# Tanh in f32 and its low part for all features of a stage at once, in a GRU followed by a Runge-Kutta scan

## The chip, the cores and the metric

The kernel runs on the 8 cores of one Trainium2 chip. Each core takes 8 of the 64 sequences of the batch through all 64 time steps; the cores do not exchange anything. The metric is the device time of the slowest core in microseconds (us).

## What is computed

Two recurrences run over the same 64 steps, each with a residual sum. The first is a GRU cell of 512 features, the second one a step of a coupled FitzHugh-Nagumo system by the classical Runge-Kutta rule, driven by the output of the first:

```python
# GRU, for each step
r = sigmoid(i_r + h_r);  z = sigmoid(i_z + h_z);  n = tanh(i_n + r * h_n)
h = (1 - z) * n + z * h
x = x + h
# Runge-Kutta, for each step: the derivative is taken four times
dq = q - q**3 / 3 - p + drive + tanh(q) @ coupling.T + bias
dp = EPSILON * (q + ALPHA - BETA * p)
q_next = q + DT / 6 * (dq1 + 2 * dq2 + 2 * dq3 + dq4)      # clipped, as p_next is
out = x + q_next
```

`i_*` and `h_*` are products of the input and of the state with 512 x 1536 weights; `coupling` is 512 x 512.

## The kernel before

Features lie on the 128 partitions in `KC = 4` blocks, the 8 sequences in the columns, so that a state is 128 x 32 numbers. All engines' programs are written out by hand, each in its own order, and meet at semaphores; nothing reorders them. Arithmetic is f32, but products run in f16 with weights and states split into a high and a low f16 part.

A step has four **stages**, one for each derivative. For a stage `n` (numbered through all steps; stage 0 to 3 of a step is `n % 4`):

- ScalarE (`tanh`, lines 446 and 447) takes tanh of the new q twice for each of two **halves** of the features (`HALVES`, two blocks each, 128 x 16): once as f16 into the high columns of `mov`, and once as f32 into `t32`.
- VectorE (`low_tanh`, line 707) subtracts the f16 value from the f32 one and writes the low part into other columns of `mov`. A half's subtraction waits for `t32_done`.
- TensorE (`stage`, line 289) multiplies by the coupling matrix into `cur`, in two passes of 16 matmuls: the first with the low weights `cpl_lo`, which reads the high part of tanh alone and waits for `th_done` half by half, the second with the high weights `cpl_hi`, which reads high and low part. In the second pass the first four matmuls read half 0, the next four half 1; these eight end the first half of the output, the last eight the second.
- VectorE then forms the next q from that sum in two steps for each half: `part` from the low columns and `base`, q from the high columns and `part` (`add_low` and `next_q`). Besides it makes the cubic term (`square` writes `sq`, `cubic` writes `v`, `add_base` writes `base`), sums of the Runge-Kutta rule (`lin`), and the gates of the GRU of the next step. GpSimd makes other sums of two tensors (`zs`, `lin`, `rhn`, `npre`, `hmn`, the residuals `x` and `y`), and ScalarE scaled copies and the gates' functions.

Between the stages TensorE has the next step's GRU products to do: 32 matmuls into `rn_b` behind stage 3, 32 into `rn_b` behind stage 0, 32 into `z_b` behind stage 1. Behind stage 2 there is nothing, except in the middle of the run, where a few input products for the second half of the sequence (`x_b`, `late_input_row`) are put there. The new h is made behind the q of stage 2 and passed to GpSimd for the residual `x`, to ScalarE for `hmov`.

The order of VectorE is written out in a loop over the steps, stage by stage: in stage 0 the subtraction of half 0 comes ahead of `sq`, that of half 1 between `sq` and `v`; in stages 1 to 3 the order is `sq`, half 0, `v`, half 1.

Of the kernel before, what the change touches and what calls it, by code (L numbers as in the profile page):

```python
# [9 lines left out]
ALU = mybir.AluOpType  # L10
# [39 lines left out]
def gru_fhn(nc, x, cond, w_ih, w_hh, vecs_in, coupling, out):  # L50
# [54 lines left out]
    with ctx:  # L105
# [75 lines left out]
        def flat(t):  # L181
            return t[:, :, :].rearrange("p k b -> p (k b)")
# [42 lines left out]
        def _(pe):  # L225
# [56 lines left out]
            def stage(n, turned=0):  # L282

                banks, t = cur[(n + turned) % 2], mov[(n + turned) % 2]

                def product(wp, m, mh, k, cols, start=False):
                    i = m - HALVES[mh][0]
                    slot = banks[mh][:, i * SLOT:(i + 1) * SLOT]
                    return nc.tensor.matmul(slot[:, cols], wp[:, k, m * P:(m + 1) * P], t[:, k, cols],  # L289
                                            start=start, stop=False, skip_group_check=True)  # L290


                for kh, (k0, k1) in enumerate(HALVES):
                    pe.wait_ge(th_done, 2 * n + kh + 1)
                    for mh, (m0, m1) in enumerate(HALVES):
                        for m in range(m0, m1):
                            for k in range(k0, k1):
                                product(cpl[1], m, mh, k, WITH_LOW_WEIGHTS, start=m == m0 and k == 0)

                for mh, (m0, m1) in enumerate(HALVES):  # L300
                    for kh, (k0, k1) in enumerate(HALVES):
                        if mh == 0:
                            pe.wait_ge(tl_done, 2 * n + kh + 1)
                        for m in range(m0, m1):
                            for k in range(k0, k1):
                                last = product(cpl[0], m, mh, k, WITH_HIGH_WEIGHTS)
                    last.then_inc(cur_sum, 1)
# [40 lines left out]
            def forget(h_count, stages):  # L348

                if h_count:  # L350
                    pe.sem_inc(hlo_done, -h_count)
                pe.sem_inc(th_done, -2 * stages)
                pe.sem_inc(tl_done, -2 * stages)

# [33 lines left out]
        def _(act):  # L390
# [47 lines left out]
            def tanh(n):  # L438
# [4 lines left out]
                for hf, (k0, k1) in enumerate(HALVES):  # L443
                    if n > 0:
                        act.wait_ge(q_done, 2 * (n - 1) + hf + 1)
                    nc.scalar.activation(mov[n % 2][:, k0:k1, HI], src[:, k0:k1, :], ACT.Tanh).then_inc(th_done, 1)  # L446
                    nc.scalar.activation(t32[:, k0:k1, :], src[:, k0:k1, :], ACT.Tanh).then_inc(t32_done, 1)  # L447

            def next_p_term(t, i, src):
                scaled(zterm[i], src, PN[i]).then_inc(zterm_done, 1)  # L450
# [174 lines left out]
        def _(dve):  # L625
# [75 lines left out]
                    dve.wait_ge(lin_done[s], (s + 1) * t + i)  # L701
                    axpy(lin[s], q[i - 1], term(s, i), lin[s]).then_inc(lin_done[s], 1)

            def low_tanh(n, hf):
                k0, k1 = HALVES[hf]
                dve.wait_ge(t32_done, 2 * n + hf + 1)
                nc.vector.tensor_tensor(mov[n % 2][:, k0:k1, LO], t32[:, k0:k1, :], mov[n % 2][:, k0:k1, HI],  # L707
                                        ALU.subtract).then_inc(tl_done, 1)

            def clip_q(t):  # L710

# [95 lines left out]
            for t in range(T):  # L807
# [2 lines left out]

                if t > 0:
                    clip_q(t)
                low_tanh(n, 0)
                square(n)
                low_tanh(n, 1)
                cubic(n)
                add_base(t, 0)
                add_term(t, 1, 0)
# [4 lines left out]
                add_term(t, 1, 1)  # L823

                square(n + 1)
                low_tanh(n + 1, 0)
                cubic(n + 1)
                low_tanh(n + 1, 1)
                add_base(t, 1)
                if more:  # L830
                    if t + 1 == HALF_T:
# [10 lines left out]
                add_term(t, 2, 2)  # L842

                square(n + 2)
                low_tanh(n + 2, 0)
                cubic(n + 2)
                low_tanh(n + 2, 1)
                if t + 1 == STEPS:
                    dve.wait_ge(gi_done, 7)
                if more:  # L850
# [12 lines left out]
                if more:  # L863
                    new_h(t + 1)
                square(n + 3)
                low_tanh(n + 3, 0)
                cubic(n + 3)
                low_tanh(n + 3, 1)
                if t + 2 < T:
                    low_h(t + 2)  # L870
                add_base(t, 3)
# [45 lines left out]
```

## Time and profile before

| | us |
|---|---|
| median of 3 runs | 462.65 (461.83 to 463.31) |
| the profiled execution | 462.28 |
| its span on the slowest core, first to last instruction | 460.4 |
| TensorE matmul busy | 409.7 (89%) |
| VectorE busy | 430.3 (93%) |
| ScalarE busy | 294.7 (64%) |
| GpSimd busy | 221.5 (48%) |

In the profile PE is TensorE, DVE VectorE, ACT ScalarE, POOL GpSimd; L289 is line 289 of the kernel. Instructions of one engine overlap: one takes about 0.2 us from start to end, but the next can start 0.1 us later (TensorE: 0.18 and 0.025 us), so that busy shares are no measure of how much more an engine could do. A line of the timeline with x2 or x16 is a run of equal instructions, with the start of the first and the time to the end of the last.

### The profile page before, as it was taken

What the parts mean: (1) busy time and instruction counts of PE and PEld (TensorE: products, weight loads), DVE (VectorE), ACT (ScalarE), POOL (GpSimd) and SP (SyncE); (2) the same over time, 40 slices, a digit from 0 to 9 for tenths busy, and PEclk for the clock granted to TensorE, in tenths of its full rate; (3) what the DMA queues carried; (4) which work ended last, traced back from release to release, by engine and by line L of the source; (5) the groups of instructions that cost most, each with busy time, mean ns of one, the idle gap of its engine ahead of it and who ended that gap; (6) DMA issues with size and microseconds to landing.
All of it is one profiled execution on the core that took longest, in us unless ns stands there. A gap on an engine that the chain in (4) does not pass through costs nothing.

```text
span 460.4 us, 37349 instructions; the slowest of 8 cores (457.9 to 460.4 us)
## 1 busy us (share of the span) xinstructions
PE 409.7 (89%) x14672; PEld 397.2 (86%) x14672; DVE 430.3 (93%) x3429; ACT 294.7 (64%) x2043; POOL 221.5 (48%) x914
## 2 busy tenths in 40 slices
PE   0797898999999999999999889988898889988894
PEld 0697888999999999999998888988898888988894
DVE  2868999999999999999999999999999999999996
ACT  3786656666666666666666666666666666666663
POOL 0004665554455445544554555554554555555552
PEclk9998799999999999999999999999999999999996
DMA  6980000000000000000000000000000000000000
GB/s 150 327 258 4 6 6 0 6 14 1 2 1 13 1 1 1 1 14 1 1 1 17 2 1 1 1 14 1 1 1 12 1 1 1 1 14 1 1 1 14
DMA packets 5839, 10.27 MB, mean 22 GB/s; under 512 B 896, under 2 KB 1920, under 8 KB 5760
## 3 DMA queue, kind: packets, MB, share of 16 engines
q1 hardware_dynamic: 5760, 9.47, 6.9%
q14 instruction: 60, 0.49, 0.3%
q8 instruction: 19, 0.31, 0.3%
HBM read 8.42 MB, written 1.05 MB: 21 GB/s over the span
## 4 chain that ended last, share of the span: by engine, by line
PE 79%; DVE 7%; ACT 4%; SPq 3%; issue 3%; DMA 3%; POOL 0%; POOLq 0%; DVEq 0%
PE cur L289 45%; PE rn_b L265 11%; PE rn_b L263 11%; PE z_b L265 6%; PE z_b L263 5%; SPq L215 3%; ACT mov L446 3%; PE x_b L231 3%; DMA whh_raw<-in_w_hh 3%; DVE part L627 2%; DVE q L627 2%; DVE lin L627 1%; DVE mov L707 1%; ACT gi L406 0%; DVE w L627 0%
## 5 line engine op out<-in xcount | busy, mean ns | idle before, releaser
L289 PE MATMUL cur<-mov,cpl_lo 128*128 128x32 f16 x4096 | 143.1, 177 | 31.9 <-ACT mov L446 30.5
L289 PEld LDWEIGHTS cur<-mov,cpl_lo 128*128 128x128 f16 x4096 | 122.4, 96 | 39.9 <-ACT mov L446 37.9
L289 PE MATMUL cur<-mov,cpl_hi 128*128 128x32 f16 x4096 | 146.5, 177 | 1.2 <-DVE mov L707 1.2
L289 PEld LDWEIGHTS cur<-mov,cpl_hi 128*128 128x128 f16 x4096 | 125.2, 96 | 2.0 <-DVE mov L707 1.7
L263 PE MATMUL rn_b<-hmov,whh_lo 128*128 128x32 f16 x2048 | 118.5, 177 | 0.0
L265 PE MATMUL rn_b<-hmov,whh_hi 128*128 128x32 f16 x2048 | 118.5, 176 | 0.0
L446 ACT ACTIVATE mov<-q 128x16 f16<-128x16 f32 x384 | 79.6, 207 | 52.2 <-DVE q L627 52.2
L263 PEld LDWEIGHTS rn_b<-hmov,whh_lo 128*128 128x128 f16 x2048 | 108.4, 96 | 0.0
L265 PEld LDWEIGHTS rn_b<-hmov,whh_hi 128*128 128x128 f16 x2048 | 108.2, 95 | 0.0
L707 DVE TENSOR_TENSOR mov<-t,mov 128x16 f16<-128x16 f32 x512 | 91.2, 178 | 5.7
L627 DVE SCALAR_TENSOR_TENSOR part<-cur,base 128x16 f32<-128x16 f32 x512 | 86.4, 174 | 4.0 <-PE cur L289 1.0
L531 POOL TENSOR_TENSOR zs<-zs,zterm 128x32 f32<-128x32 f32 x192 | 48.3, 252 | 65.1 <-ACT zterm L395 65.0
L447 ACT ACTIVATE t<-q 128x16 f32<-128x16 f32 x384 | 76.6, 199 | 0.0
L263 PE MATMUL z_b<-hmov,whh_lo 128*128 128x32 f16 x1024 | 59.6, 177 | 0.6 <-issue 0.6
L446 ACT ACTIVATE mov<-qraw 128x16 f16<-128x16 f32 x128 | 26.6, 208 | 51.7 <-DVE qraw L627 51.7
L265 PE MATMUL z_b<-hmov,whh_hi 128*128 128x32 f16 x1024 | 59.6, 177 | 0.0
L627 DVE SCALAR_TENSOR_TENSOR q<-cur,part 128x16 f32<-128x16 f32 x384 | 58.8, 169 | 0.0
L263 PEld LDWEIGHTS z_b<-hmov,whh_lo 128*128 128x128 f16 x1024 | 54.4, 96 | 0.7 <-issue 0.7
L265 PEld LDWEIGHTS z_b<-hmov,whh_hi 128*128 128x128 f16 x1024 | 54.3, 96 | 0.0
L531 POOL TENSOR_TENSOR lin<-lin,lin_term 128x32 f32<-128x32 f32 x192 | 47.9, 250 | 9.7 <-DVE hn L627 0.4
L627 DVE SCALAR_TENSOR_TENSOR v<-sq,q 128x32 f32<-128x32 f32 x256 | 51.3, 200 | 0.0
L721 DVE TENSOR_TENSOR sq<-q 128x32 f32<-128x32 f32 x256 | 50.8, 198 | 0.0
(80 smaller groups left out, 808.2 us busy)
## 6 DMA issues: line engine op xcount, KB each, us to landing
wih_raw<-in_w_ih SPq DMA_DIRECT2D x12, 256.0 KB, 8.5
whh_raw<-in_w_hh SPq DMA_DIRECT2D x12, 256.0 KB, 9.7
xr<-in_x SPq DMA_DIRECT2D x2, 512.0 KB, 9.8
cpl_raw<-in_coupling SPq DMA_DIRECT2D x4, 256.0 KB, 11.8
out<-y SPq DMA_DIRECT2D x8, 128.0 KB, 2.1
vecs<-in_vecs SPq DMA_DIRECT2D x1, 14.0 KB, 2.1
h<-in_cond SPq DMA_DIRECT2D x1, 16.0 KB, 6.9
```

What stands on the lines that cost most here:

```text
L215: sp.dma_start(to[:, k, gate_features(gate)], source[k * P:(k + 1) * P, gate_features(gate)]).then_inc(arrived[gate][k], 16)
L231: last = nc.tensor.matmul(out_cols, wp, xp, start=start and k == e == 0, stop=False, skip_group_check=True)
L263: nc.tensor.matmul(slot[:, WITH_LOW_WEIGHTS], whh[1][:, k, m * P:(m + 1) * P], hmov[:, k, WITH_LOW_WEIGHTS], start=first and i == k == 0, ...
L265: last = nc.tensor.matmul(slot[:, WITH_HIGH_WEIGHTS], whh[0][:, k, m * P:(m + 1) * P], hmov[:, k, WITH_HIGH_WEIGHTS], start=False, stop=Fa ...
L289: return nc.tensor.matmul(slot[:, cols], wp[:, k, m * P:(m + 1) * P], t[:, k, cols], start=start, stop=False, skip_group_check=True)
L446: nc.scalar.activation(mov[n % 2][:, k0:k1, HI], src[:, k0:k1, :], ACT.Tanh).then_inc(th_done, 1)
L447: nc.scalar.activation(t32[:, k0:k1, :], src[:, k0:k1, :], ACT.Tanh).then_inc(t32_done, 1)
L531: return nc.gpsimd.tensor_tensor(flat(o), flat(a), flat(b), op)
L627: return nc.vector.scalar_tensor_tensor(out=o, in0=a, scalar=k, in1=b, op0=op0, op1=op1)
L707: nc.vector.tensor_tensor(mov[n % 2][:, k0:k1, LO], t32[:, k0:k1, :], mov[n % 2][:, k0:k1, HI], ALU.subtract).then_inc(tl_done, 1)
L721: nc.vector.tensor_tensor(flat(sq), flat(q[s]), flat(q[s]), ALU.mult).then_inc(sq_done, 1)
```

## The change

The f32 tanh is one instruction for both halves, behind the two f16 ones. The subtraction is one instruction for both halves; in stage 0 it stands between `sq` and `v`, in stages 1 to 3 behind `v`. TensorE's second pass waits for it once, ahead of its first matmul, in place of once for each half. `t32_done` and `tl_done` count one for each stage. The f16 tanh, the first pass and the matmuls stay as they were.

```diff
@@ stage (TensorE)
                 for mh, (m0, m1) in enumerate(HALVES):
                     for kh, (k0, k1) in enumerate(HALVES):
-                        if mh == 0:
-                            pe.wait_ge(tl_done, 2 * n + kh + 1)
+                        if mh == kh == 0:
+                            pe.wait_ge(tl_done, n + 1)
@@ tanh (ScalarE)
                     nc.scalar.activation(mov[n % 2][:, k0:k1, HI], src[:, k0:k1, :], ACT.Tanh).then_inc(th_done, 1)
-                    nc.scalar.activation(t32[:, k0:k1, :], src[:, k0:k1, :], ACT.Tanh).then_inc(t32_done, 1)
+                nc.scalar.activation(flat(t32), flat(src), ACT.Tanh).then_inc(t32_done, 1)
@@ low_tanh (VectorE)
-            def low_tanh(n, hf):
-                k0, k1 = HALVES[hf]
-                dve.wait_ge(t32_done, 2 * n + hf + 1)
-                nc.vector.tensor_tensor(mov[n % 2][:, k0:k1, LO], t32[:, k0:k1, :], mov[n % 2][:, k0:k1, HI],
-                                        ALU.subtract).then_inc(tl_done, 1)
+            def low_tanh(n):
+                dve.wait_ge(t32_done, n + 1)
+                nc.vector.tensor_tensor(mov[n % 2][:, :, LO], t32[:, :, :], mov[n % 2][:, :, HI], ALU.subtract).then_inc(tl_done, 1)
@@ VectorE's order, stage 0
-                low_tanh(n, 0)
                 square(n)
-                low_tanh(n, 1)
+                low_tanh(n)
                 cubic(n)
...
@@ VectorE's order, stage 3 (stages 1 and 2 alike)
                 square(n + 3)
-                low_tanh(n + 3, 0)
                 cubic(n + 3)
-                low_tanh(n + 3, 1)
+                low_tanh(n + 3)
```

How the instructions stand in a row, at the three places that matter. VectorE in stage 3, from the new h to E, before (`mov<-t,mov` is the subtraction):

```order
L680 TENSOR_TENSOR h<-zd,n_gate 128x32 [waits x1_done,zd_done]
L721 TENSOR_TENSOR sq<-q 128x32 [waits q_done]
L707 TENSOR_TENSOR mov<-t,mov 128x2x8 [waits t32_done]
L627 SCALAR_TENSOR_TENSOR v<-sq,q 128x32 [waits sq_done]
L707 TENSOR_TENSOR mov<-t,mov 128x2x8 [waits t32_done]
L627 SCALAR_TENSOR_TENSOR hmov<-h,hmov 128x4x8 [waits hhi_done]
L627 SCALAR_TENSOR_TENSOR base<-v,lin 128x32 [waits lin4_done,v_done]
```

The same place now:

```order
L680 TENSOR_TENSOR h<-zd,n_gate 128x32 [waits x1_done,zd_done]
L719 TENSOR_TENSOR sq<-q 128x32 [waits q_done]
L627 SCALAR_TENSOR_TENSOR v<-sq,q 128x32 [waits sq_done]
L706 TENSOR_TENSOR mov<-t,mov 128x4x8 [waits t32_done]
L627 SCALAR_TENSOR_TENSOR hmov<-h,hmov 128x4x8 [waits hhi_done]
L627 SCALAR_TENSOR_TENSOR base<-v,lin 128x32 [waits lin4_done,v_done]
```

The subtraction of half 0 has gone from its place ahead of `v`; the one that is left, of all 32 columns, stands behind it.

TensorE in the second pass of a stage (the first line is the end of the first pass, the last two the product that follows), with - and + for what goes and comes:

```order
 L289 MATMUL cur<-mov,cpl_lo 128x32 x7
 L289 MATMUL cur<-mov,cpl_hi 128x32 [waits tl_done]
-L289 MATMUL cur<-mov,cpl_hi 128x32 x3
-L289 MATMUL cur<-mov,cpl_hi 128x32 [waits tl_done]
-L289 MATMUL cur<-mov,cpl_hi 128x32 x11
+L289 MATMUL cur<-mov,cpl_hi 128x32 x15
 L263 MATMUL rn_b<-hmov,whh_lo 128x32 [waits hlo_done]
 L265 MATMUL rn_b<-hmov,whh_hi 128x32
```

The second wait, ahead of the fifth matmul, is gone, and all 16 stand behind the first.

ScalarE at the tanh of stage 1, and the scaled copies behind it, before:

```order
L446 ACTIVATE mov<-q 128x2x8 [waits q_done]
L447 ACTIVATE t<-q 128x16
L446 ACTIVATE mov<-q 128x2x8 [waits q_done]
L447 ACTIVATE t<-q 128x16
L395 ACTIVATE zterm<-q 128x32
```

And now:

```order
L446 ACTIVATE mov<-q 128x2x8 [waits q_done] x2
L447 ACTIVATE t<-q 128x32
L395 ACTIVATE zterm<-q 128x32
```

The two f16 tanh now follow each other, and the f32 tanh of both halves comes third.

## Rows read from the trace of the kernel before

**Rows 1.** The page, parts 1 and 4: busy us per engine; chain, shares by engine.
```profile
PE 409.7 (89%) x14672; PEld 397.2 (86%) x14672; DVE 430.3 (93%) x3429; ACT 294.7 (64%) x2043; POOL 221.5 (48%) x914
...
PE 79%; DVE 7%; ACT 4%; SPq 3%; issue 3%; DMA 3%; POOL 0%; POOLq 0%; DVEq 0%
```

**Rows 2.** Waits in 36:86, 86:232 and 232:451 us: total us, times, longest.
```profile
PE cur L289 <- ACT mov L446: 4.2, 7, 0.6
...
PE cur L289 <- ACT mov L446: 4.5, 11, 0.4
...
PE cur L289 <- ACT mov L446: 19.4, 33, 0.6
```

**Rows 3.** Groups by line, whole span: busy us, mean ns of one, idle before.
```profile
L432 ACT ACTIVATE n_gate<-npre 128x32 f32<-128x32 f32 x64 | 14.3, 224 | 0.8 <-POOL npre L579 0.8
```

**Rows 4.** Timeline, stage 3 at 300.4 us: start us, us taken, engine, line, operation.
```profile
300.48 0.17 DVE L627 SCALAR_TENSOR_TENSOR q<-cur,part 128x16 f32<-128x16 f32 x1
300.50 0.22 ACT L446 ACTIVATE mov<-q 128x16 f16<-128x16 f32 x1 [0.21 <-DVE q L627]
...
300.62 0.20 ACT L447 ACTIVATE t<-q 128x16 f32<-128x16 f32 x1
300.71 0.18 DVE L721 TENSOR_TENSOR sq<-q 128x32 f32<-128x32 f32 x1
300.73 0.20 ACT L446 ACTIVATE mov<-q 128x16 f16<-128x16 f32 x1
...
300.77 0.58 PE L289 MATMUL cur<-mov,cpl_lo 128*128 128x32 f16 x16 [0.60 <-ACT mov L446]
...
300.86 0.18 DVE L707 TENSOR_TENSOR mov<-t,mov 128x16 f16<-128x16 f32 x1
300.87 0.28 POOL L544 TENSOR_TENSOR x<-xr,h 128x32 f32<-128x32 f32 x1 [0.78 <-DVE h L680]
...
300.95 0.25 DVE L627 SCALAR_TENSOR_TENSOR v<-sq,q 128x32 f32<-128x32 f32 x1
...
301.12 0.16 DVE L707 TENSOR_TENSOR mov<-t,mov 128x16 f16<-128x16 f32 x1
...
301.20 0.60 PE L289 MATMUL cur<-mov,cpl_hi 128*128 128x32 f16 x16
301.21 0.18 DVE L627 SCALAR_TENSOR_TENSOR hmov<-h,hmov 128x32 f16<-128x32 f32 x1
301.31 0.18 DVE L627 SCALAR_TENSOR_TENSOR base<-v,lin 128x32 f32<-128x32 f32 x1
301.35 0.25 POOL L531 TENSOR_TENSOR zs<-zs,zterm 128x32 f32<-128x32 f32 x1 [0.20 <-ACT zterm L395]
301.41 0.24 DVE L627 SCALAR_TENSOR_TENSOR E<-x,drive_bias 128x32 f32<-128x32 f32 x1
...
301.65 0.18 PE L263 MATMUL rn_b<-hmov,whh_lo 128*128 128x32 f16 x1
```

**Rows 5.** Timeline, stage 1 of a later step, at 342.5 us.
```profile
342.49 0.29 DVE L627 SCALAR_TENSOR_TENSOR q<-cur,part 128x16 f32<-128x16 f32 x2
...
343.01 0.55 PE L289 MATMUL cur<-mov,cpl_lo 128*128 128x32 f16 x16
343.41 0.56 PE L289 MATMUL cur<-mov,cpl_hi 128*128 128x32 f16 x16
```

**Rows 6.** Timeline, stage 0 of that later step, at 341 us.
```profile
341.18 0.20 ACT L447 ACTIVATE t<-qraw 128x16 f32<-128x16 f32 x1
...
341.44 0.26 POOL L569 TENSOR_TENSOR y<-x,q 128x32 f32<-128x32 f32 x1 [0.92 <-DVE q L713]
...
341.52 0.23 DVE L721 TENSOR_TENSOR sq<-q 128x32 f32<-128x32 f32 x1
...
341.78 0.58 PE L289 MATMUL cur<-mov,cpl_hi 128*128 128x32 f16 x16
...
342.21 0.18 PE L263 MATMUL rn_b<-hmov,whh_lo 128*128 128x32 f16 x1
```

More of the change, by code:

```diff
@@ L352, in forget @@
                 pe.sem_inc(th_done, -2 * stages)
-                pe.sem_inc(tl_done, -2 * stages)
+                pe.sem_inc(tl_done, -stages)
             def to_third(n, turned):
@@ L825, in _ @@
                 square(n + 1)
-                low_tanh(n + 1, 0)
                 cubic(n + 1)
-                low_tanh(n + 1, 1)
+                low_tanh(n + 1)
                 add_base(t, 1)
@@ L844, in _ @@
                 square(n + 2)
-                low_tanh(n + 2, 0)
                 cubic(n + 2)
-                low_tanh(n + 2, 1)
+                low_tanh(n + 2)
                 if t + 1 == STEPS:
```

## The prediction

> **What bounds the kernel now.** I read the chain that ended last first, then who waits for whom, then the timeline of one step. The chain is four fifths TensorE [rows 1]: matmuls follow each other without a break, and work of another engine stands in a step's chain at one place only. That place is between the stages 2 and 3 of a step, where no other product is left to fill in: TensorE waits for the tanh of the new q. The waits tell how often [rows 2]: 7 times in the first steps (0.6 us each), 11 times at up to 0.4 us in the middle, 33 times at 0.6 us later. With the middle steps that are not on that list (late input rows fill the gap whole) and the last step the 64 steps divide into 40 with a full gap, 11 with a part of it covered, 12 with none, and the last. So a change pays or costs where TensorE waits, or would begin to. I look at each of the four stages of a step: when its second pass (the high weights) could begin by TensorE, and when the low part of tanh is there.
>
> **Removed and added.** ScalarE: 512 f32 tanh of 16 columns become 256 of 32. One of 32 takes 0.22 us, by the tanh of the candidate [rows 3], one of 16 takes 0.20 [rows 4]. VectorE: 512 subtractions become 256. TensorE loses the second wait on tl_done, but the one that is left covers all features: 16 matmuls of the second pass now stand behind it, where the first 4 needed only half 0. Nothing is added to a DMA queue, SP or GpSimd. Both engines that get shorter have slack almost everywhere, so the removed instructions by themselves are costed at nothing; what counts is the time at which the low part is whole. Three links are the same in each stage: ScalarE's end to TensorE's start is 0.05 us (the tanh ends at 300.72, its matmul starts at 300.77), which I take for VectorE to TensorE too; to VectorE or ScalarE it is 0.03 to 0.04 (t ends at 300.82, its subtraction starts at 300.86); 16 matmuls take 0.40 us without a wait [rows 5]; and a phase that starts on a wait runs 0.01 to 0.03 longer (0.43 in [rows 4], part of it a second wait).
>
> **Stage 3, behind the gap [rows 4].** The first pass starts at 300.77, the second at 301.20, and rn_b follows at 301.65: 0.45 us for 16 matmuls, so about 0.05 are lost already, on the low part of half 1 that ends at 301.28. Half 0 was there at 301.04, and its 4 matmuls hid some of that. In the new order sq, v, low for both. v cannot start before sq ends at 300.89, and GpSimd's x has started at 300.87. The trace shows what that means: v ends at 301.20, x at 301.15; E ends at 301.65, GpSimd's zs at 301.60; in [rows 6] sq ends at 341.75, GpSimd's y at 341.70. Each of these VectorE instructions took 0.23 to 0.25 us instead of the usual 0.18, and each ended 0.05 us after the GpSimd instruction that had begun before it. So v ends 0.05 after x in the new kernel too. x itself took 0.28 with the old subtraction of half 0 begun 0.01 before it; zs took 0.25. With no such neighbour x should end at 301.12, v at 301.17. The subtraction of 32 columns ends 0.10 behind v (the distance of the ends of hmov and base, both of 32 columns), 301.27. TensorE starts its second pass at 301.32 and ends it at 301.72 to 301.75 against 301.65: a cost of 0.07 to 0.10, I take **0.09**. If x keeps its 0.28 it is 0.11. If v were not held at all, ScalarE would set the time: half 1 of q is there at 300.65, its f16 tanh can start at 300.68 by that 0.03, now that no f32 tanh stands before it, the f32 tanh 0.12 later (as mov and t at 300.50 and 300.62), which ends at 301.02; a subtraction from 301.05 to 301.24 puts the second pass at 301.29 and its end at about 301.70: 0.05. These are the bounds: 0.05 and 0.11.
> By the Trainium skill, SBUF — State Buffer, section "Who interferes with whom", a VectorE instruction with two inputs in SBUF and a GpSimd instruction that reads SBUF exclude each other, and the one that starts first keeps the port to its end. The three pairs of rows agree with it; by it the term is 0.09, without it 0.05.
> The earlier f16 tanh of half 1 shortens the first pass by up to 0.03 (0.43 to 0.40), but the second still waits for the low part, so this gives nothing. Behind the subtraction on VectorE stand hmov, base and E; hmov's low part, for which the next products wait, ends at about 301.37 instead of 301.39. part waits for TensorE's sum and shifts with it. The 0.09 thus pass whole to the next stage.
>
> **Stage 0 [rows 6].** The f16 tanh of half 1 takes the slot at 341.18 at the earliest, where an f32 tanh stands now; the f32 tanh for both halves follows 0.12 later and ends after 341.51. The subtraction then finds y running (341.44 to 341.70), so it ends at 341.75 by the same 0.05, and TensorE can start at 341.80 where it would be ready at 341.78. It loses 0.02 and a little for starting on a wait, but no longer the 0.03 which the second wait costs today (341.78 to 342.21 is 0.43). Net 0.00 to 0.01; I take **0.01**. Were the subtraction not held by y, the 0.03 would go: a gain of 0.02 to 0.03, the lower bound.
>
> **Stages 1 and 2 [rows 5].** q's second half ends at 342.78 (342.49 and 0.29); f16 tanh of half 1 from 342.81, the f32 one 0.11 to 0.12 later and 0.22 long: it ends at 343.14 to 343.15. The subtraction begins at 343.17 to 343.18 and takes 0.18 to 0.19, and 0.05 more brings TensorE to 343.40 to 343.42. TensorE is ready at 343.41. Today nothing is lost here. So 0.00, or 0.01 plus what a start on a wait costs, up to 0.03; I take **0.02** for each of the two stages, whose distances from sum to sum are the same.
>
> **Sum.** Full gap: 40 x (0.09 + 0.01 + 2 x 0.02) = 5.6 us. Part covered: TensorE starts about 0.2 later there (waits of 0.4 instead of 0.6), its second pass not before 301.35 by the clock of rows 4, when the low part is nearly there: 11 x (0.01 + 0.05) = 0.7. Covered: 12 x 0.05 = 0.6. Last step, some 0.1. Together 7.0. The profiled execution took 462.28 us, of which 460.4 are its span and 1.9 lie around it and do not change: 462.28 + 7.0 = **469.3**. The profiled time is 0.37 below the median of the runs, 462.65, which the range covers.
>
> **Rivals.**
> (a) *GpSimd does not hold up v and the subtractions.* Then stage 3 costs 0.05, stage 0 gains 0.02, and 1 and 2 cost nothing: 40 x 0.05 - 63 x 0.02 = 0.7, or 463.0. For it: the rows show ends of instructions, not what they wait for. Against it: three pairs in two windows end 0.05 apart.
> (b) *The low part comes later still in stage 2.* GpSimd has a sum of the gates running there, and v, now ahead of the subtraction, can be held by it; with another 0.05 in that stage, 63 x 0.05 = 3.2 more: 472.5. For it: the order puts v first in stages 1 to 3. Against it: fewer instructions on ScalarE ahead of GpSimd's sums let these start earlier too.
> (c) *Faster: VectorE's instruction stream is what sets the step.* It is busy 93% of the span [rows 1]. Each removed subtraction frees a slot of 0.09 us (from 300.86 to v's start at 300.95); 256 of them are 23 us, which would give 439. It decides if part, the first instruction of VectorE on a finished sum, starts when VectorE comes free and not when TensorE is done. Against it: the chain has 7% VectorE and 79% TensorE [rows 1], and in stages 0 and 1 no gap lies behind the sums at all.
> The Trainium skill, VectorE: DVE Perf Modes, section "Rules for kernel authors", advises to minimise the count of VectorE instructions rather than the semaphores; by that rule alone the change pays, and this rival is what it would give. The trace speaks against it here, by the chain's shares.
>
> **How the numbers follow.** Forecast 0.75, (a) 0.08, (b) 0.12, (c) 0.05. About 0.3%, 1.4 us, is what a measurement tells from no change: (a) falls within it, (c) is faster, the rest slower: 0.87 slower, 0.08 same, 0.05 faster. The forecast's own low end takes 0.07 and 0.01 for stages 3 and 0 and nothing for 1 and 2: 40 x 0.08 + 23 x 0.01 = 3.4, 465.7. Its high end takes 0.11, 0.01 and twice 0.03: 40 x 0.18 + 23 x 0.07 = 8.8, 471.1. The range reaches from 465.7 some way into (b), to 472.0.
>
> **What would show it.** In the new trace VectorE's subtraction of stage 3 ends about 0.50 us behind the start of the first pass, and TensorE's second pass starts 0.05 after it, with a wait on VectorE of some 0.1 us in 40 steps; v ends 0.05 after x, and x takes 0.25. In stage 0 the subtraction ends 0.05 after y. In stages 1 and 2 the second pass starts no more than 0.03 late. The gap from the end of stage 2 to stage 3 stays 0.6. If the step shrinks at the gap, or part starts earlier behind the sums, (c) is right; if v ends before x, (a).

## The result: 2.4% slower, and more than forecast

| | before | after |
|---|---|---|
| median of 4 runs each, us | 462.37 (461.83 to 463.31) | 473.57 (473.15 to 474.19) |
| ratio to the kernel before | | 1.0241 (95% interval 1.0219 to 1.0263) |
| profiled execution, us | 462.28 | 473.28 |
| its span on the slowest core, us | 460.4 | 471.5 |

The forecast was 469.3 with a range of 465.7 to 472.0. The sign and the place were right; the loss is 11.2 us where 7.0 were added up, and 473.57 lies above the range.

**The profile after.** Of the page, busy time and the chain that ended last, the answer to [rows 1]:

```profile
PE 421.1 (89%) x14672; PEld 404.3 (86%) x14672; DVE 422.0 (90%) x3173; ACT 283.9 (60%) x1787; POOL 222.8 (47%) x914
...
PE 79%; DVE 7%; SPq 3%; ACT 3%; issue 3%; DMA 2%; POOL 0%; POOLq 0%; DVEq 0%
```

VectorE and ScalarE have 256 instructions less each and 8 and 11 us less to do, and the chain still belongs to TensorE. Who waits for whom, in 86 to 236 and in 236 to 462 us (us in all, times, longest), the answer to [rows 2]:

```profile
PE cur L289 <- ACT mov L446: 3.5, 11, 0.3
...
PE cur L289 <- ACT mov L446: 19.5, 33, 0.8
```

The wait at the gap between the stages 2 and 3 is hardly changed: 33 times and 19.5 us where it was 19.4, 11 times and 3.5 us where it was 4.5 [rows 2]. The loss is not there. It is in what follows the gap. Stage 3 of a usual step (step 45), the answer to [rows 4]:

```profile
347.03 0.57 PE L289 MATMUL cur<-mov,cpl_lo 128*128 128x32 f16 x16 [0.60 <-ACT mov L446]
347.07 0.21 ACT L447 ACTIVATE t<-q 128x32 f32<-128x32 f32 x1
347.13 0.25 POOL L544 TENSOR_TENSOR x<-xr,h 128x32 f32<-128x32 f32 x1 [0.89 <-DVE h L680]
...
347.19 0.24 DVE L627 SCALAR_TENSOR_TENSOR v<-sq,q 128x32 f32<-128x32 f32 x1
...
347.35 0.18 DVE L706 TENSOR_TENSOR mov<-t,mov 128x32 f16<-128x32 f32 x1
347.46 0.18 DVE L627 SCALAR_TENSOR_TENSOR hmov<-h,hmov 128x32 f16<-128x32 f32 x1
347.56 0.18 DVE L627 SCALAR_TENSOR_TENSOR base<-v,lin 128x32 f32<-128x32 f32 x1
...
347.59 0.57 PE L289 MATMUL cur<-mov,cpl_hi 128*128 128x32 f16 x16
```

The chain of the prediction can be read off: x takes 0.25 and ends at 347.38, v is held to 347.43, the subtraction ends at 347.53, the second pass starts at 347.59, that is 0.56 behind the first; in [rows 4] it was 0.43. The 0.13 us that TensorE loses are not in the list of waits, since the last matmul of the first pass runs until 347.60; the starts of the two passes show them. Stage 0 of the same step, the answer to [rows 6], and stage 1, the answer to [rows 5]:

```profile
348.81 0.55 PE L289 MATMUL cur<-mov,cpl_lo 128*128 128x32 f16 x16
...
348.87 0.26 POOL L569 TENSOR_TENSOR y<-x,q 128x32 f32<-128x32 f32 x1 [1.02 <-DVE q L711]
...
348.98 0.20 DVE L706 TENSOR_TENSOR mov<-t,mov 128x32 f16<-128x32 f32 x1
...
349.24 0.57 PE L289 MATMUL cur<-mov,cpl_hi 128*128 128x32 f16 x16
...
350.38 0.21 ACT L447 ACTIVATE t<-q 128x32 f32<-128x32 f32 x1
...
350.46 0.55 PE L289 MATMUL cur<-mov,cpl_lo 128*128 128x32 f16 x16
...
350.63 0.19 DVE L706 TENSOR_TENSOR mov<-t,mov 128x32 f16<-128x32 f32 x1
...
350.88 0.57 PE L289 MATMUL cur<-mov,cpl_hi 128*128 128x32 f16 x16
```

In stage 0 the subtraction ends at 349.18, 0.05 behind y, and the second pass starts at 349.24. In stage 1 it starts 0.42 behind the first where it was 0.40.

**Where the 11 us are.** One instruction of VectorE, the clip of q, runs once in each step. First and last start of it over the same steps, before in the first block and after in the second: in each block the first row spans 24 steps, with the late input rows in the gap, and the second row the 33 steps that follow.

```profile
L713 DVE TENSOR_SCALAR q<-qraw x25: 180/182/183, 86.1 to 244.0; 128x32 f32<-128x32 f32 x25
L713 DVE TENSOR_SCALAR q<-qraw x34: 181/182/183, 244.0 to 457.8; 128x32 f32<-128x32 f32 x34
```
```profile
L711 DVE TENSOR_SCALAR q<-qraw x25: 172/181/183, 86.5 to 247.7; 128x32 f32<-128x32 f32 x25
L711 DVE TENSOR_SCALAR q<-qraw x34: 180/181/182, 247.7 to 468.8; 128x32 f32<-128x32 f32 x34
```

| stretch | before | after | more | by the prediction's sum |
|---|---|---|---|---|
| to the first of these rows | 86.1 | 86.5 | 0.4 | 7 x 0.14 = 1.0 |
| 24 steps, gap covered or partly | 157.9 | 161.2 | 3.3 | 11 x 0.06 + 12 x 0.05 = 1.3 |
| 33 steps, full gap | 213.8 | 221.1 | 7.3 | 33 x 0.14 = 4.6 |
| behind the last | 2.6 | 2.7 | 0.1 | 0.1 |

A mean of 7.3 / 33 = 0.22 us hides two things. The usual step of the 33 went from 6.47 to 6.65 us, 0.18; over 33 steps that is 5.9. The other 1.4 sit in single steps of 6.77 to 6.96 us, which the kernel before hardly has; with steps counted from stage 3 to stage 3, as from here on, the steps 33, 35, 39, 42, 44, 52, 56 and 61 are such on each of the eight cores. Of the usual step, stage by stage (from the first pass of a stage to that of the next, medians of steps 34 to 59 of the two traces):

| stage | before | after | more | forecast |
|---|---|---|---|---|
| 3 | 1.681 | 1.775 | 0.094 | 0.09 |
| 0 | 1.630 | 1.650 | 0.020 | 0.01 |
| 1 | 1.604 | 1.640 | 0.036 | 0.02 |
| 2 | 1.555 | 1.586 | 0.031 | 0.02 |

So there were three questions for the chip: is the chain of stage 3 what the prediction says; which of the merged instructions gives what; and where do the single long steps come from.

### The profile page after: what moved, and what is told of

The parts are those of the page before. It is cut to its first block, busy times and chain, and to the rows that moved or that the text cites. A ratio compares the mean times of both kernels' runs of the same rounds, so it can differ in the third digit from the quotient of the medians.

```text
span 471.5 us, 36837 instructions; the slowest of 8 cores (469.3 to 471.5 us)
## 1 busy us (share of the span) xinstructions
PE 421.1 (89%) x14672; PEld 404.3 (86%) x14672; DVE 422.0 (90%) x3173; ACT 283.9 (60%) x1787; POOL 222.8 (47%) x914
## 4 chain that ended last, share of the span: by engine, by line
PE 79%; DVE 7%; SPq 3%; ACT 3%; issue 3%; DMA 2%; POOL 0%; POOLq 0%; DVEq 0%
PE cur L289 46%; PE rn_b L265 10%; PE rn_b L263 10%; PE z_b L263 5%; PE z_b L265 5%; SPq L215 3%; PE x_b L231 3%; ACT mov L446 2%; DVE part L627 2%; DMA whh_raw<-in_w_hh 2%; DVE q L627 2%; DVE lin L627 1%; DVE sq L719 1%; DVE w L627 0%; ACT gi L406 0%
## 5 line engine op out<-in xcount | busy, mean ns | idle before, releaser
L289 PEld LDWEIGHTS cur<-mov,cpl_hi 128*128 128x128 f16 x4096 | 120.2, 96 | 7.0 <-DVE mov L706 2.7
L446 ACT ACTIVATE mov<-q 128x16 f16<-128x16 f32 x384 | 69.6, 216 | 71.4 <-DVE q L627 71.3
L446 ACT ACTIVATE mov<-qraw 128x16 f16<-128x16 f32 x128 | 22.0, 216 | 56.5 <-DVE qraw L627 56.5
L706 DVE TENSOR_TENSOR mov<-t,mov 128x32 f16<-128x32 f32 x256 | 49.1, 192 | 0.0
L569 POOL TENSOR_TENSOR y<-x,q 128x32 f32<-128x32 f32 x64 | 16.8, 262 | 62.9 <-DVE q L711 62.9
```

What stands on the lines that cost most here:

```text
L569: nc.gpsimd.tensor_tensor(y_cols(t), x1[t % 2][:, :, :], q[0][:, :, :], ALU.add).then_inc(y_done, 1)
L706: nc.vector.tensor_tensor(mov[n % 2][:, :, LO], t32[:, :, :], mov[n % 2][:, :, HI], ALU.subtract).then_inc(tl_done, 1)
```

## Experiments: the parts of the change

All runs are compared with runs of the kernel before on the same chip; "over before" is the difference of the two medians.

**One wait for both halves, the rest as before.**

```diff
-                        if mh == 0:
-                            pe.wait_ge(tl_done, 2 * n + kh + 1)
+                        if mh == kh == 0:
+                            pe.wait_ge(tl_done, 2 * n + 2)
```

> The kernel before, with halves on ScalarE and VectorE as they were, but TensorE waits for both low parts ahead of the first matmul of the second pass. It separates the wait from the merged instructions. Theory A (TensorE's start on the later half is the cost, and the merged instructions give part of it back by being ready earlier): the low part of half 1 ends at 0.51 us behind the first pass of stage 3, so the pass starts at 0.57 and ends 0.10 later than before; stages 0 to 2 lose 0.10, 0.09 and 0.09 by the same sum, 0.37 us in a full step: about 21 us more than before, 484. Theory B (the merged instructions are what costs, in ScalarE or VectorE): at most 2 us more than before.

485.29 us, ratio 1.0478 (1.0452 to 1.0503): 22.0 over before, as A has it. The two waits of the kernel before hid the second half's way through ScalarE and VectorE behind four matmuls. Making one tanh and one subtraction of two, in the change's order, gives 11 of the 22 back, no more. Part of the 22 is TensorE's clock: the usual step of this run takes 6.85 us, 0.38 more than before, but 6.93 us where the granted clock is at 1.2 GHz for a part of it.

**Which of the two merged instructions gives it back.** First VectorE's merging alone, with ScalarE's halves (against the kernel after):

```diff
-                nc.scalar.activation(flat(t32), flat(src), ACT.Tanh).then_inc(t32_done, 1)
+                    nc.scalar.activation(t32[:, k0:k1, :], src[:, k0:k1, :], ACT.Tanh).then_inc(t32_done, 1)
...
-                dve.wait_ge(t32_done, n + 1)
+                dve.wait_ge(t32_done, 2 * n + 2)
```

> Of the change, VectorE's part and TensorE's single wait alone: ScalarE makes the f32 tanh per half again (f16, f32, f16, f32 as before), VectorE waits for both and subtracts once. In the kernel before the second f32 tanh of a stage ends 0.61 us behind the start of the stage's last qraw, in the changed kernel the single one 0.55 behind it. Theory A (what decides is when the last f32 tanh is there; ScalarE's saved instruction brings it 0.03 to 0.07 earlier): stage 3 as in the changed kernel, since GpSimd's x holds the subtraction there anyway; stages 0 to 2 later by 0.04 to 0.07 each, some 0.15 x 63 = 9 us above the changed kernel: 482. Theory B (VectorE's saved instruction is what gives back): near the changed kernel, 474 to 476.

487.74 us, ratio 1.0525 (1.0495 to 1.0556): 24.5 over before, 13 worse than the change. Then ScalarE's merging alone, with two subtractions one behind the other:

```diff
-                nc.vector.tensor_tensor(mov[n % 2][:, :, LO], t32[:, :, :], mov[n % 2][:, :, HI], ALU.subtract).then_inc(tl_done, 1)
+                for k0, k1 in HALVES:
+                    nc.vector.tensor_tensor(mov[n % 2][:, k0:k1, LO], t32[:, k0:k1, :], mov[n % 2][:, k0:k1, HI],
+                                            ALU.subtract).then_inc(tl_done, 1)
...
-                            pe.wait_ge(tl_done, n + 1)
+                            pe.wait_ge(tl_done, 2 * n + 2)
```

> The complement: ScalarE makes the f32 tanh once, TensorE waits once, and VectorE subtracts in two halves one behind the other. Its program is 64 instructions per step, the 128th at the first subtraction of stage 0. Theory A (the subtraction's end is the last thing to come, and a second instruction on VectorE starts 0.09 to 0.10 behind the first): second pass 0.08 later than in the changed kernel in every stage, 0.08 x 4 x 63 = 20 us, less 1 for the single long steps: 485 to 492 if no stage hides it, 478 if only two stages show it. Theory B (VectorE's merging is worth little): 473 to 476.

490.31 us, ratio 1.0586 (1.0553 to 1.0618): 27.0 over before. A holds in both, and the first loss came out larger than forecast (487.74 for 482). Stage 1 in the first kernel, then in the second:

```profile
346.76 0.55 PE L289 MATMUL cur<-mov,cpl_lo 128*128 128x32 f16 x16
346.78 0.20 ACT L447 ACTIVATE t<-q 128x16 f32<-128x16 f32 x1
...
347.01 0.19 DVE L706 TENSOR_TENSOR mov<-t,mov 128x32 f16<-128x32 f32 x1
...
347.26 0.49 PE L289 MATMUL cur<-mov,cpl_hi 128*128 128x32 f16 x13
```
```profile
348.03 0.55 PE L289 MATMUL cur<-mov,cpl_lo 128*128 128x32 f16 x16
...
348.20 0.26 DVE L707 TENSOR_TENSOR mov<-t,mov 128x16 f16<-128x16 f32 x2
...
348.52 0.54 PE L289 MATMUL cur<-mov,cpl_hi 128*128 128x32 f16 x15
```

The second pass starts 0.50 and 0.49 behind the first, where the change has 0.42. In the first kernel the last f32 tanh is what comes late (346.98 against 346.76; after the change 350.59 against 350.46), in the second the end of two subtractions (0.26 us for the pair). By stages the usual step is longer than that of the change by 0.06, 0.08 and 0.08 in the stages 0 to 2 and by nothing in stage 3 of the first kernel, where GpSimd's x sets the time anyway, and by 0.12, 0.07, 0.07 and 0.07 in the second. Undoing either merging thus costs more than the whole loss of the change. But neither gains anything alone: at the full clock the usual step takes 6.86 us in the first kernel and 6.93 in the second, where the single wait with all halves, and VectorE in its old order, takes 6.85 and the change 6.65. (With 1.2 GHz for a part of the step, both take 0.08 more.) Only the two together shorten the step.

**GpSimd's hold on v, by two ways.** First by order: in stage 3 the subtraction ahead of v.

> The changed kernel with the subtraction ahead of v in stage 3 alone. Theory A (in stage 3 v is held to the end of GpSimd's x, and the subtraction waits behind v): the subtraction, ready at 0.28 us behind the start of the first pass, is then itself held to x's end at 0.35 and ends at about 0.40 instead of 0.50; the second pass starts at 0.46 instead of 0.56. 0.10 us in 40 steps, some 0.08 in 11: 4.5 to 5 us less than the changed kernel, about 468.8. Theory B (the f32 tanh of both halves is what comes late in stage 3): no change, 473.6.

473.47 us, ratio 1.0227 (1.0204 to 1.0249). Stage 3:

```profile
318.82 0.57 PE L289 MATMUL cur<-mov,cpl_lo 128*128 128x32 f16 x16 [0.60 <-ACT mov L446]
318.85 0.21 ACT L447 ACTIVATE t<-q 128x32 f32<-128x32 f32 x1
318.92 0.25 POOL L544 TENSOR_TENSOR x<-xr,h 128x32 f32<-128x32 f32 x1 [0.89 <-DVE h L680]
...
319.10 0.19 DVE L706 TENSOR_TENSOR mov<-t,mov 128x32 f16<-128x32 f32 x1 [0.15 <-ACT t L447]
...
319.35 0.57 PE L289 MATMUL cur<-mov,cpl_hi 128*128 128x32 f16 x16
```

My number was wrong, and by the time B holds. The subtraction starts as soon as the f32 tanh is there, overlaps x, and is not lengthened by it: it ends 0.47 behind the first pass's start, 0.03 earlier than in the kernel after and no more. A reading that fits all rows shown here is that a held instruction ends at the later of two times, its own end and 0.05 behind GpSimd's; here its own (319.29) is later than 319.17 + 0.05. Without the hold the f32 tanh of both halves thus sets the time, and the hold costs only the 0.03 by which x is later. The usual step does take 6.62 us, 0.03 less than in the kernel after, yet the sum of all steps is the same. Second by x itself, made to wait for v:

```diff
-                pool.wait_ge(h_done, t + 1)
+                pool.wait_ge(*((v_done, 4 * t) if t > 0 else (h_done, 1)))
```

> The changed kernel, where GpSimd's x of a step waits for the cubic of stage 3 instead of for the new state, so that it can't stand between VectorE's square and cubic. Theory A (GpSimd's x holds the cubic and through it the subtraction, as the prediction had it): the cubic of stage 3 takes 0.19 us instead of 0.24 and ends at 0.34 behind the start of the first pass instead of 0.40; the subtraction starts when the f32 tanh is there (0.28) and ends at 0.47 instead of 0.50; the second pass starts 0.03 earlier, 1.2 us off the whole. Rival B (the f32 tanh of all features is the last to come, whatever GpSimd does): the second pass starts within 0.01 of where it did, the time within 0.5 us. Rival C: x, begun 0.3 later, holds up E or the sums behind it, and the time rises.

```profile
334.05 0.57 PE L289 MATMUL cur<-mov,cpl_lo 128*128 128x32 f16 x16 [0.60 <-ACT mov L446]
...
334.20 0.19 DVE L627 SCALAR_TENSOR_TENSOR v<-sq,q 128x32 f32<-128x32 f32 x1
...
334.33 0.19 DVE L706 TENSOR_TENSOR mov<-t,mov 128x32 f16<-128x32 f32 x1
...
334.48 0.27 POOL L544 TENSOR_TENSOR x<-xr,h 128x32 f32<-128x32 f32 x1 [1.22 <-DVE v L627]
...
334.57 0.49 PE L289 MATMUL cur<-mov,cpl_hi 128*128 128x32 f16 x13
```

Without x beside it v takes 0.19 instead of 0.24, the second pass starts 0.52 behind the first, and the usual step is 6.62 us: A, to the hundredth. That a VectorE instruction with two inputs in SBUF waits for a GpSimd one that began before it is what the Trainium skill states (SBUF — State Buffer, section "Who interferes with whom"), and this run shows it by taking the neighbour away. Yet the time was 473.69 us, ratio 1.0233 (1.0215 to 1.0251), where 1.2 us less than with the change were due, as in the run before. I come back to this below. The same edit in the kernel before:

> The kernel before with the same change of GpSimd's wait alone: x behind the cubic of stage 3. Theory A: the cubic isn't held (0.19 instead of 0.25 us), the second half's subtraction starts with its tanh (0.30 instead of 0.35) and ends 0.04 earlier, the fifth matmul of the second pass comes at about 0.54 instead of 0.57: 0.03 x 40 = 1.2 us less than the kernel before. Rival B: the second half's subtraction was hidden behind the first four matmuls already, the same time within 0.4 us. Rival C: x, begun later, delays E and the sums, and the time rises.

462.94 us, ratio 1.0005 (0.9994 to 1.0016): no difference that can be measured. The fifth matmul of the second pass does come 0.04 earlier and the usual step is 6.45 instead of 6.47 us, which A had; the first steps of the run are longer, and the sum is B's. No version came out of it that beats the kernel before.

## Experiments: the single long steps

The page counts what the instruction streams fetch (queue: packets, MB, share), here after the change:

```profile
q14 instruction: 56, 0.46, 0.3%
q8 instruction: 19, 0.31, 0.3%
```

In q14 0.46 MB in 56 packets is 8.2 KB each; at 64 bytes for an instruction (the Trainium skill, Vector Engine (DVE) Microarchitecture Reference, section "Instruction fetch and dispatch (NX sequencer)") that is 128 instructions. The trace lists every instruction of an engine, the wait instructions included. VectorE, ScalarE and GpSimd have 3884, 1793 and 1499, together 56.1 times 128; in the kernel before they have 4140, 2049 and 1499, together 60.1 times 128, and q14 has 60 packets. In both traces a packet starts behind each 128th instruction of VectorE, 0.66 us (median) after it. In the kernel before a step of VectorE has exactly 64 instructions, so every 128th is the same one, in the second half of the run `sq` of stage 0 in every second step, and the steps with it are no longer than those without. After the change a step has 60 and the place wanders through the step. At 10 of the 24 such places behind step 10 that instruction begins 0.15 to 0.34 us late for no other cause that the trace shows, and seven of the long steps (33, 35, 42, 44, 52, 56, 61) hold it or begin right behind it. The eighth, step 39, does not: there GpSimd's second lin of stage 1 starts 0.68 us behind the first (311.08 and 310.40), where 0.39 is usual, and by the same count it is a 128th instruction of GpSimd's program. That program is the same in the kernel before, where lin is late by as much in step 39 and step 40 takes 6.57 us. Step 44, to be held against stage 3 above, where base follows hmov by 0.10:

```profile
340.67 0.18 DVE L627 SCALAR_TENSOR_TENSOR hmov<-h,hmov 128x32 f16<-128x32 f32 x1
...
341.08 0.19 DVE L627 SCALAR_TENSOR_TENSOR base<-v,lin 128x32 f32<-128x32 f32 x1 [0.23 <-issue]
```

base, the 128th, starts 0.41 behind hmov, waiting for nothing that the profile shows ("issue"); part, which needs it, goes late with it. To test this, the place was moved by instructions that do nothing: waits on a load that ended long ago.

**The kernel before, with the place moved:** 7 more wait instructions ahead of the loop put it on the second part of stage 3, in the second half of the run. (Two such waits in a row make one instruction: the trace has 4147 for 4140.)

```diff
-            dve.wait_ge(vec_in, 16)
+            for _ in range(14):
+                dve.wait_ge(vec_in, 16)
```

> The kernel before with seven instructions more ahead of the loop on VectorE (waits on a semaphore that is met), nothing else: 64 instructions to a step stay, but every place in the program moves by seven. Theory A: the pause at every 128th instruction, which fell on sq of stage 0 behind a wait, now falls on the second part of stage 3 in every second step, whose sum TensorE's next stage needs: 0.12 to 0.2 us in 31 steps, 3.5 to 6 us more than before, about 466.5. Theory B: seven instructions ahead of the loop cost nothing, 462.4.

466.19 us, ratio 1.0066 (1.0045 to 1.0087): 2.9 over before, A. The steps executed are the same; from step 30 on they alternate between 6.47 and 6.64 us. On the eight cores the 33 steps from there on take 216.7 to 217.8 us, in the kernel before 213.6 to 214.3.

**The kernel after, with 64 instructions per step again.** Three placements of the four waits were run. The first put one ahead of sq in stage 0 and of v in the others (and shifted the place to the first part of stage 3):

> The changed kernel with four waits more per step in VectorE's program, on a semaphore that was met long ago, one in each stage, and nine instructions' worth of such waits ahead of the loop. A step of VectorE's program counted 64 instructions before the change and 60 after it. Theory A (VectorE pauses 0.2 to 0.3 us at every 128th instruction, and with 60 to a step these places wander through the step, where with 64 they stay): with 64 again, and the place set on part of stage 3, where VectorE waits for TensorE anyway, the single long steps of the changed kernel (6.77 to 6.97 us instead of 6.65) go, 1.5 to 2.5 us less than the changed kernel's 473.6, about 471.6; the usual step stays at 6.65. Theory B (the long steps come of the merged instructions or of TensorE's clock): no change, 473.6, or a little more for the added waits.

487.16 us, ratio 1.0520 (1.0498 to 1.0542). Both expectations missed: v starts 0.29 behind sq instead of 0.22 when a wait instruction stands between, which lengthens every step, and the steps alternate by a further 0.15 to 0.23, since at the place I had thought hidden the pause was not. The second put them ahead of part, where VectorE waits anyway:

```diff
+                for _ in range(2):
+                    dve.wait_ge(vec_in, 16)
                 add_low(n, 0)
```

> The changed kernel with four met waits more per step on VectorE (one ahead of the first part of stages 0 and 1, two ahead of that of stage 2), where VectorE stands waiting for TensorE's sums anyway; VectorE's program is then 64 instructions per step again, as before the change, and its every 128th instruction from step 32 on is the subtraction of stage 0 in every second step, which waits for the f32 tanh (in steps 16 to 31 the cubic behind it). Theory A (the single steps of 6.77 to 6.97 us come of VectorE pausing at every 128th instruction of its program, and the change from 64 to 60 per step makes that place wander onto work that nothing hides): the long steps vanish, every full step takes 6.64 to 6.68 us, about 1.4 us less in steps 30 to 61 and 0.4 before them: 9.3 us above the kernel before instead of 11.2. Theory B (the long steps come of something else, the granted clock for one): they stay, 11.2 above.

495.14 us, ratio 1.0692 (1.0677 to 1.0707), far from both. The added waits stand with the wait for TensorE, and in stage 1 part now starts 0.39 us behind the matmul that it waits for instead of 0.21; that is in the path of every step. But the steps from 32 on do not alternate (7.00 to 7.15). So the kernel could still serve to move the place alone, by 55 wait instructions ahead of the loop:

> The kernel of the run before (four met waits more per step) with 55 more wait instructions ahead of the loop, which shift the place alone: from step 32 on the 128th instruction is the first q of stage 0 in every second step, where step 33 of the changed kernel lost 0.18 us. Theory A: the steps alternate between about 6.65 and 6.85 us, 16 x 0.2 = 3.2 us more than the run before in steps 32 to 62, and as much as 2 us more in the earlier ones (second q of stage 0 there): 3 to 5 us above it. Theory B: the same time as the run before within 0.7 us, since what each step executes is the same.

499.74 us, ratio 1.0807 (1.0789 to 1.0825): 4.6 over the run before it, within A's 3 to 5. First and last clip over 33 steps, of the run before and of this one, and the q of stage 0 in two steps that follow each other:

```profile
L711 DVE TENSOR_SCALAR q<-qraw x34: 180/181/183, 258.6 to 491.4; 128x32 f32<-128x32 f32 x34
```
```profile
L711 DVE TENSOR_SCALAR q<-qraw x34: 180/181/182, 259.0 to 494.9; 128x32 f32<-128x32 f32 x34
...
331.57 0.29 DVE L627 SCALAR_TENSOR_TENSOR part<-cur,base 128x16 f32<-128x16 f32 x2
331.99 0.26 DVE L627 SCALAR_TENSOR_TENSOR q<-cur,part 128x16 f32<-128x16 f32 x2
...
338.83 0.29 DVE L627 SCALAR_TENSOR_TENSOR part<-cur,base 128x16 f32<-128x16 f32 x2
339.04 0.29 DVE L627 SCALAR_TENSOR_TENSOR q<-cur,part 128x16 f32<-128x16 f32 x2
```

Where q is the 128th it starts 0.42 behind part, in the next step 0.21: the same work, 232.8 us in one kernel and 235.9 in the other. The third put the four waits ahead of instructions that nobody needs soon:

```diff
                 add_base(t, 0)
+                dve.wait_ge(vec_in, 16)
                 add_term(t, 1, 0)
...
+                    dve.wait_ge(vec_in, 16)
                     reset_high(t + 1)
...
+                    dve.wait_ge(vec_in, 16)
                     update_high(t + 1)
...
+                    dve.wait_ge(vec_in, 16)
                     drive(t + 1)
```

> The changed kernel with one met wait more per stage on VectorE, this time ahead of instructions that are no step's next in line and have 0.07 us and more until VectorE waits for TensorE: lin of stage 0, the second r of stage 1, the second z of stage 2, E of stage 3. VectorE's program is 64 instructions per step again, and from step 32 on the 128th is the subtraction of stage 0 in every second step, where the changed kernel lost nothing in step 31. Theory A (single long steps come of the 128th instruction's place): steps 30 to 62 all take 6.65 within 0.03 us but for those in which the granted clock falls; the 33 steps sum to about 219.8 us instead of 221.0, and 1.0 to 1.5 us go in all: 9.7 to 10.2 above the kernel before instead of 11.2. Theory B (something else): no less than 11 above, long steps at the same places. If the usual step itself gets longer, the added waits were not hidden and the run tells only on the single steps.

472.36 us, ratio 1.0191 (1.0165 to 1.0217), 9.1 over before, below A's 9.7 to 10.2 and far from B's 11. The usual step is 6.65 us as in the kernel after, each stage to within 0.002; the long steps at VectorE's 128th instruction are gone, and step 39 stays (6.77). Four instructions that do nothing make the changed kernel some 2 us faster. The intervals of the two ratios just miss each other (up to 1.0217, from 1.0219), but on the eight cores the 33 steps from step 30 on take 219.5 to 220.7 us where the kernel after takes 220.9 to 221.5.

**Both edits together**, the four waits and, from step 4 on, x behind v:

> The two edits together: the changed kernel with the four met waits of the run before (64 instructions per step on VectorE) and, from step 4 on, GpSimd's x behind the cubic of stage 3. Theory A (moving x takes 0.03 us off each full step, as the usual step showed, and in the run that had this edit alone single long steps hid the sum of it): usual step 6.62, steps 30 to 62 about 218.8 us instead of 219.8, 0.8 to 1.2 us less than the met waits alone: 8.0 to 8.4 us above the kernel before. Theory B (the next wait or the clock gives it back whatever the long steps do): steps 30 to 62 within 0.3 us of 219.8, 9 us above the kernel before.

471.28 us, ratio 1.0177 (1.0160 to 1.0195), 8.3 over before: A. First and last clip over 33 steps with x moved alone, with the waits alone, with both:

```profile
L711 DVE TENSOR_SCALAR q<-qraw x34: 172/181/182, 248.5 to 469.1; 128x32 f32<-128x32 f32 x34
```
```profile
L711 DVE TENSOR_SCALAR q<-qraw x34: 181/181/182, 247.5 to 467.6; 128x32 f32<-128x32 f32 x34
```
```profile
L711 DVE TENSOR_SCALAR q<-qraw x34: 180/181/183, 246.7 to 465.5; 128x32 f32<-128x32 f32 x34
```

220.6, 220.1 and 218.8 us, against 221.1 of the kernel after. With the place of the 128th instruction held still, moving x is worth 1.3 us there (0.8 by the medians over before); with the place wandering, more than half of it was lost in single steps. Another part of the same loss is TensorE's clock. Windows of one step each of the kernel after, steps 35, 36, 39 and 40 (us, busy time and count of each engine, granted clock, DMA):

```profile
279.80:286.50 6.70, 6.10 (x228) 5.88 (x225) 6.13 (x49) 3.96 (x28) 3.33 (x15) 1.00 0.00 1
286.50:293.20 6.70, 6.10 (x227) 5.91 (x225) 6.19 (x49) 3.91 (x28) 3.32 (x14) 0.75 0.00 1
306.40:313.20 6.80, 6.17 (x225) 5.90 (x225) 6.38 (x51) 4.07 (x28) 3.38 (x14) 1.00 0.06 22
313.20:320.00 6.80, 6.20 (x225) 6.01 (x226) 6.27 (x51) 4.00 (x28) 3.38 (x14) 0.75 0.00 1
```

The steps 35 and 39 are long ones (6.77). In the step behind each the granted clock is at 1.2 GHz for a part of the time, and that step takes 6.78 us too, though no instruction of VectorE in it is late. Between 90 and 450 us the trace after has 2 to 5 such falls per core, that before none or one, the run with the four waits none to two. How the sum divides between the late instruction and the clock that falls behind it, and whether the one brings the other, no run separates.

## Why the prediction was right, and where it failed

- **What bounds the kernel: right.** TensorE's chain keeps 79%, the gap keeps its 33 waits of 19.5 us, and 256 instructions less on each of two engines did not shorten the step. Rivals (a) and (c) are out: v ends 0.05 behind x in the usual step, and part starts 0.21 us behind the eighth matmul of the second pass in the stages 3 and 1 of both kernels, so VectorE waits for the sum. (b) is out too: in stage 2 the second pass is 0.02 late and v, with 0.19 us, is not held.
- **Stage 3: right, in size and mechanism.** Forecast 0.09, measured 0.094; subtraction to end at 0.50, measured 0.50; x 0.25. Taking x away gives 0.03 of it back (1.745), where the prediction's lower bound without the hold was 0.05 for the stage and 0.064 was measured: the f32 tanh stands close behind, as computed there.
- **Stage 0: small error.** 0.020 for 0.01. The subtraction ends 0.05 behind y as forecast.
- **Stages 1 and 2: mis-sized.** This is the step "0.00, or 0.01 plus what a start on a wait costs, up to 0.03; I take 0.02". They cost 0.036 and 0.031. The second pass is late by 0.02 as forecast (0.42 for 0.40); on top comes 0.014 for a first matmul that waits: its successor starts 0.039 behind it instead of 0.025. The high end, 0.03 each, was the right value. All 63 steps pay this, also the 23 whose gap is covered, so a usual full step costs 0.18 for 0.14, a covered one 0.09 for 0.05, a partly covered one about 0.12 for 0.06. Over 33, 12 and 11 steps that is 1.3 + 0.5 + 0.7 = 2.5 us.
- **"The removed instructions by themselves are costed at nothing": the step whose mechanism failed.** It looked for slack on the engines only. Taking 4 instructions per step out of VectorE's program moved every 128th one off a place where it was hidden in each second step. The four idle waits bring back 2.1 us by the medians over before (9.1 for 11.2), 1.0 of them in the 33 steps (220.1 for 221.1). In the kernel before, the same thing could be made to cost 2.9 us by moving the place alone. The sum had no term for it, and no row ahead of the prediction shows it, because there it was hidden.
- **The first seven steps** cost 0.4 for 1.0 on the two cores compared here, which hid part of the error by chance: by the medians of all eight cores they cost about 0.9.

The sum, put right: 7.0 + 2.5 + 2.1 - 0.6 = 11.0 us, against 11.1 between the two spans. So two terms of the sum failed, one too small and one set to nothing. With the place held still the change costs 9.1, or 471.5 us: 0.3 above the high end of the prediction's own sum (8.8), but inside the range up to 472.0. What took the time out of the range is the cost that nothing in it stood for.

## What to carry to other kernels

Before two half-sized steps are merged, ask who uses the first half: here four matmuls on half 0 hid the way of half 1 through two engines, one wait in their place cost 22 us, and the merged instructions, which pay only together, gave 11 of them back. When instructions are taken out of a long written-out program, its length changes too: compare the usual step with the mean over many steps, and where single steps are long at places that wander, count the instructions from one such place to the next. An instruction that does nothing is a test for that, if it stands where neither a result nor a released wait passes through it.

## What was not expected of the hardware

- VectorE can lose 0.15 to 0.34 us at a 128th instruction of its program, wait instructions counted. The Trainium skill, Runtime: NRT & Kernel Launch, section "Instruction fetch mechanics", has blocks of 16 KiB and the cost of crossing from one to the next mostly hidden. Here the packets of q8 have that size (0.31 MB in 19), but those of q14, which carry VectorE's program, are 8.2 KB, and the crossing cost 0.2 us at the first q of stage 0 in every second step (4.6 us in a run). In the traces of the two kernels, of the shifted kernel before and of the three placements with their variant, a packet of q14 starts behind each 128th instruction, a median of 0.64 to 0.68 us after it, late or not. The late instruction has begun by then, so it does not wait for that packet; what holds it, no run shows. Nor is it settled why some places show nothing: sq of stage 0 in the kernel before, the subtraction in steps 27, 31 and 54 after, the second q of stage 1 in step 37, and the second q of stage 0 in the first half of the shifted kernel before, on time at eleven places of eleven. The subtraction waits for ScalarE anyway; the second q hardly waits for more than its predecessor.
- A wait that is met already is not free. Between sq and v it cost 0.07 us (0.29 for 0.22); beside a wait for TensorE it put 0.18 us between the sum and its first use; ahead of lin, r, z and E it cost nothing that the usual step shows.
- A matmul that waits holds the next one back by 0.014 us beyond the wait itself (0.039 for 0.025).
- Slower steps went with a lower granted clock: mean 0.98 to 0.99 on the cores before, 0.96 to 0.98 after, 0.89 to 0.92 with ScalarE's merging alone.
